# A new order of scores, transfers, splits and combined weights in a fused cross-attention and latent-attention kernel

### Which function is being tuned?

```python
x = x + xattn(layernorm(x), ctx)   # 16 heads of 96, 4 key/value heads; keys: 512 context rows + 32 own
x = x + latent_attn(layernorm(x))  # 32 heads; q = rms(x Wqa) Wqb; kv = rms(x Wkva) Wkvb; rope; causal
x = x + layernorm(x) @ W.T + bias

def xattn(latents, context):
    hidden = concatenate([context, latents], 1)
    q, k, v = latents @ Wq.T, hidden @ Wk.T, hidden @ Wv.T
    return softmax(q k.T / sqrt(96)) v @ Wo.T
```

### What does the change do?

Seven orders are altered; no arithmetic is. In the cross attention, the scores of a group come after the group's projection or output projection, and VectorE subtracts the low keys ahead of the maximum. The last batch's keys are all sent ahead of the last third of the output weights; GpSimd splits the attention halves ahead of the last four output weights; VectorE splits the last group ahead of the normalisation. In the latent attention, combinations stand between queries, latent scores, weighted latents and products in another order, combinations 6 and 7 use the banks of the latent scores and 8 that of the pair bank which the first product doesn't take. ScalarE's list of copies follows TensorE's new order; `absorbed_low(1)` is taken in two parts, and one transposition of the queries is moved ahead of a transposition of weights. Where the list of the diff has "...", these accompanying moves are left out.

```diff
@@ -291,7 +290,13 @@
-            return B_PAIR + p % 2 if p < HP else B_LAT + p % 2
+            if p < 6 or p == 8:
+                return B_PAIR + p % 2
+            return B_LAT + (p + (p > 8)) % 2
+
+        def pbank(t):
+
+            return B_PAIR + 1 - t
...
@@ -416,11 +421,10 @@
                     out_weights(1)
-                    keys(B - 1, par, 0, 2)
+                    keys(B - 1, par)
                     sp.wait_ge(s_q_low, B)
                     rope_save(2)
-                    keys(B - 1, par, 2, NK)
                 if left(b) == 1:
@@ -521,10 +525,10 @@
             each_batch(pool, beside)
-            wox_low(0, 10)
+            wox_low(0, 8)
             half_low(0)
             half_low(1)
-            wox_low(10, 12)
+            wox_low(8, 12)
...
@@ -959,14 +969,12 @@
                         high(b + 2, par, 2 * g + 1)
+                    if ahead and g >= 2:
+                        k_low(b + 2, par, g - 2)
                     if ahead and g == KV - 1:
-                        k_low(b + 2, par, 1)
+                        query_low(b + 2, par)
                     if more or g + 2 < KV:
                         largest_negated(n + 2, (g + 2) % KV)
-                    if ahead and g == 2:
-                        k_low(b + 2, par, 0)
-                    if ahead and g == KV - 1:
-                        query_low(b + 2, par)
                     if last and g >= 1:
@@ -983,20 +991,29 @@
                 batch(b, b % 2)
+            o_out(B - 1, KV - 1)
+            o_split(KV - 1)
             dve.wait_ge(s_rope_saved, 96)
             normalise(2, 0, 1)
-            o_out(B - 1, KV - 1)
-            o_split(KV - 1)
...
@@ -1097,38 +1116,41 @@
             dve.stream_shuffle(kpT[:, 2], kpT[:, 1], PARTNER).then_inc(s_key_partner, 1)
-            for q in range(2, 5):
-                rope(q)
+            rope(2)
+            rope(3)
+            rope(4)
+            combined_low(0)
+            combined_low(1)
             mask(0)
             mask(1)
-            for p in range(EARLY):
-                combined_low(p)
+            combined_low(2)
+            combined_low(3)
             rope(5)
             rope(6)
+            rope(7)
             total(0)
             total(1)
-            rope(7)
+            combined_low(4)
             back(0)
             back(1)
-            combined_low(EARLY)
             mask(2)
             mask(3)
+            combined_low(5)
             weighted_low(0)
-            combined_low(5)
+            combined_low(6)
+            combined_low(7)
             largest(2)
-            combined_low(6)
+            combined_low(8)
             largest(3)
-            combined_low(7)
-            combined_low(8)
             combined_low(9)
             combined_low(10)
+            combined_low(11)
             back(2)
             back(3)
-            combined_low(11)
             combined_low(12)
...
@@ -1312,23 +1334,25 @@
                         at = NK * KC + 2 * KC * g
-                        project(b + 1, 1 - par, at, at + KC)
-                        scores(b, par, g + 2)
-                        project(b + 1, 1 - par, at + KC, at + 2 * KC)
+                        if ahead:
+                            project(b + 1, 1 - par, at, at + 2 * KC)
+                            scores(b, par, g + 2)
+                        else:
+                            project(b + 1, 1 - par, at, at + KC)
+                            scores(b, par, g + 2)
+                            project(b + 1, 1 - par, at + KC, at + 2 * KC)
                     elif g >= 2 and ahead:
                         at = NK * KC // 2 * (g - 2)
-                        project(b + 2, par, at, at + 3)
+                        project(b + 2, par, at, at + 6)
                         scores(b + 1, 1 - par, g - 2)
-                        project(b + 2, par, at + 3, at + 6)
                     elif g >= 2 and more:
                             pe.wait_ge(s_v_out, NV * B - 1)
-                        wox(0, 4 * (g - 2), 4 * (g - 2) + 2)
+                        wox(0, 4 * (g - 2), 4 * (g - 2) + 4)
                         scores(b + 1, 1 - par, g - 2)
-                        wox(0, 4 * (g - 2) + 2, 4 * (g - 2) + 4)
                     elif g < 2:
+                        wox(0, 8 + 2 * g, 10 + 2 * g)
                         scores(b, par, g + 2)
-                        wox(0, 8 + 2 * g, 10 + 2 * g)
                     else:
@@ -1336,9 +1360,8 @@
             attended(B - 1, (B - 1) % 2, KV - 1)
-            wox(1, 2 * OG, 3 * OG)
+            wox(1, 2 * OG, OT)
             turn(1, B_PROJ, 0, 1)
-            wox(1, 3 * OG, OT)
@@ -1434,12 +1457,16 @@
-                if p >= 2:
+                if 2 <= p < 6 or p > 10:
                     pe.wait_ge(s_combined_low, p - 1)
+                if p == 8:
+                    pe.wait_ge(s_combined_low, 5)
+                if p in (9, 10):
+                    pe.wait_ge(s_combined_low, p - 2)
                 if p == 0:
                     pe.wait_ge(s_absorbed_low, 8)
-                if p == HP:
+                if p == 6:
                     pe.wait_ge(s_mla_masked, 4)
@@ -1468,10 +1495,13 @@
                 c = slice(P * t, P * t + P)
+                pe.wait_ge(s_weighted_low, 4 * h + 4)
+                if h == 0 and first == 0:
+                    pe.wait_ge(s_combined_low, 6 + 3 * t)
                 for p in range(HP * h + first, HP * h + last):
                     w, at = wc[p // 4], 2 * (p % 4)
-                    mm = three(ps[:, B_PAIR + t, :], (och[:, p, c], ocl[:, p, c]), (w[:, at, :], w[:, at + 1, :]),
+                    mm = three(ps[:, pbank(t), :], (och[:, p, c], ocl[:, p, c]), (w[:, at, :], w[:, at + 1, :]),
                                p == 0, p == NPAIR - 1)
...
@@ -1496,32 +1526,37 @@
             turn_keys()
-            for q in range(2, 5):
-                queries(q)
+            queries(2)
+            queries(3)
+            combine(0)
+            queries(4)
+            combine(1)
             latent_scores(0)
-            for p in range(EARLY):
-                combine(p)
+            combine(2)
+            combine(3)
             for q in range(5, NQUAD):
                 queries(q)
-            combine(EARLY)
+            combine(4)
             latent_scores(1)
+            combine(5)
             weighted(0)
-            for p in range(EARLY + 1, HP):
-                combine(p)
+            combine(6)
+            combine(7)
             combine(8)
+            product(0, 0, 0, 4)
             combine(9)
-            pe.wait_ge(s_weighted_low, 4)
-            product(0, 0, 0, 4)
+            product(0, 0, 4, 6)
             combine(10)
-            product(0, 0, 4, 6)
+            product(0, 0, 6, HP)
             combine(11)
-            product(0, 0, 6, HP)
+            product(0, 1, 0, 3)
             combine(12)
             weighted(1)
-            for n in range(3):
-                product(0, 1, (0, 3, 6)[n], (3, 6, HP)[n])
-                combine(13 + n)
-            pe.wait_ge(s_weighted_low, 8)
+            product(0, 1, 3, 6)
+            combine(13)
+            product(0, 1, 6, HP)
+            combine(14)
+            combine(15)
             for t in range(TT):
```

More of the change, by code:

```diff
@@ L57 @@
 HP = NPAIR // 2
-EARLY = 4
 PARTNER = [i ^ 16 for i in range(32)]
@@ L340, in context, with keys @@
                     sp.dma_start(raw[:, k, :], A["ctxT"][b][:, k, :]).then_inc(s_ctx[k], 16)
-            def keys(b, par, first=0, last=NK):
-                for j in range(first, last):
+            def keys(b, par):
+                for j in range(NK):
                     sp.wait_ge(s_k_out, NK * b + j + 1)
@@ L667, in softmax @@
                         wox_high(0, 2)
-                    if left(b) == 1 and g < 2:
-                        wox_high(4 * (g + 1), 4 * (g + 1) + 2)
+                    if left(b) == 1 and g == 0:
+                        wox_high(4, 6)
                     if not (first and g == 0):
@@ L689, in softmax @@
                     if left(b) == 1 and g == 2:
-                        wox_high(10, 12)
+                        wox_high(8, 12)
             each_batch(act, softmax)
@@ L769, in _ @@
             key_out()
-            for q in range(2, 5):
-                query_lat(q)
-            for p in range(EARLY):
-                combined_high(p)
+            query_lat(2)
+            query_lat(3)
+            combined_high(0)
+            query_lat(4)
+            combined_high(1)
+            combined_high(2)
+            combined_high(3)
             query_lat(5)
             latent_exps(0)
+            query_lat(6)
             latent_exps(1)
-            query_lat(6)
             query_lat(7)
-            combined_high(EARLY)
+            combined_high(4)
+            combined_high(5)
             weighted_high(0)
-            for p in range(EARLY + 1, 9):
-                combined_high(p)
+            combined_high(6)
+            combined_high(7)
```

(23 more changed lines are left out.)

### What does the profiler show before the change?

One profiled execution on the slowest core, in us unless ns is written; L12 is line 12 of the kernel. 1 busy time (PEld: TensorE's weight loads), 2 busy tenths in 40 slices (PEclk: granted clock), 3 DMA queues, 4 the chain that ended last, 5 costly groups with the idle time before them and its releaser, 6 DMA issues.

```text
span 367.8 us, 6414 instructions
## 1 busy us (share of the span) xinstructions
PE 350.3 (95%) x2370; PEld 302.1 (82%) x2370; DVE 207.0 (56%) x525; ACT 130.4 (35%) x272; POOL 93.1 (25%) x80
## 2 busy tenths in 40 slices
PE   8999999999999999999999999799999999689995
PEld 6899988999989989989989989688776968335583
DVE  4864564546446355454555554245847958875446
ACT  3331215443233232423324355633236325434300
POOL 1454710460500502302302655720000002231000
PEclk9999999999999999999999999999999999989999
DMA  7998438744854154244335559759369100700001
GB/s 250 380 271 200 128 102 206 215 127 114 298 157 108 47 171 117 47 136 119 91 110 159 175 177 291 292 246 324 130 230 396 62 2 2 287 0 2 0 0 57
DMA packets 29336, 57.24 MB, mean 156 GB/s; under 512 B 9600, under 2 KB 13312, under 8 KB 28032
## 3 DMA queue, kind: packets, MB, share of 16 engines
q1 hardware_dynamic: 26768, 54.67, 47.1%
q10 hardware_dynamic: 2544, 2.25, 2.1%
HBM read 37.11 MB, written 4.06 MB: 112 GB/s over the span
## 4 chain that ended last, share of the span: by engine, by line
PE 81%; DVE 8%; DMA 4%; ACT 2%; issue 2%; POOL 1%; SPq 0%; ACTq 0%; DVEq 0%; POOLq 0%
PE ps L1160 53%; PE ps L1286 6%; PE ps L1448 4%; PE ps L1306 3%; DMA kt<-kst 2%; DMA klat<-klst 2%; PE ps L1216 2%; PE ps L1357 2%; PE ps L1430 2%; PE ps L1288 1%; PE ps L1375 1%; PE ps L1414 1%; PE ps L1415 1%; ACT pr L647 1%; DVE kst L839 1%
## 5 line engine op out<-in xcount | busy, mean ns | idle before, releaser
L466 POOL TENSOR_TENSOR hl<-raw,hh 128x512 fp32r<-128x512 f32 x24 | 31.8, 1343 | 112.5 <-DVE hh L827 112.5
L647 ACT ACTIVATE pr<-ps,small 128x544 f32<-128x544 f32 x32 | 22.9, 715 | 81.2 <-PE ps L1307 81.2
L922 DVE RECIPROCAL small<-small 128x1 f32<-128x1 f32 x32 | 5.3, 164 | 73.1 <-ACT pr L647 73.1
L1160 PE MATMUL ps<-wvh,hh 128*128 128x384 f32 x128 | 44.8, 350 | 0.2 <-ACT v L608 0.2
L1160 PE MATMUL ps<-wvl,hh 128*128 128x384 f32 x128 | 43.2, 337 | 0.0
L1160 PE MATMUL ps<-wvh,hl 128*128 128x384 f32 x128 | 43.0, 336 | 0.0
L1160 PE MATMUL ps<-hh,wkh 128*128 128x512 f32 x84 | 34.1, 406 | 0.3 <-DVE hl L883 0.3
L1286 PE MATMUL ps<-pt,v 128*96 128x128 f32 x256 | 33.2, 273 | 0.0
L916 DVE TENSOR_REDUCE small<-ps 128x1 f32<-128x544 f32 x32 | 23.2, 725 | 17.5 <-PE ps L1160 16.5
L1160 PE MATMUL ps<-hl,wkh 128*128 128x512 f32 x84 | 33.0, 392 | 0.0
L1160 PE MATMUL ps<-hh,wkl 128*128 128x512 f32 x84 | 32.8, 391 | 0.0
(11 more groups left out here) (204 smaller groups left out, 790.4 us busy)
## 6 DMA issues: line engine op xcount, KB each, us to landing
wo<-in_wob SPq DMA_DIRECT2D x4, 2048.0 KB, 8.2
raw<-in_ctxT SPq DMA_DIRECT2D x28, 256.0 KB, 4.2
kt<-kst SPq DMA_DIRECT2D x16, 384.0 KB, 3.7
kt<-kst SPq DMA_DIRECT2D x16, 256.0 KB, 3.8
wq<-in_wqT SPq DMA_DIRECT2D x3, 1024.0 KB, 14.6
woxr<-in_woxT SPq DMA_DIRECT2D x3, 1024.0 KB, 7.1
wqb<-in_wqbn SPq DMA_DIRECT2D x1, 3072.0 KB, 11.0
kt<-kst SPq DMA_DIRECT2D x16, 128.0 KB, 3.6
```

What stands on the lines that cost most here:

```text
L466: pool.tensor_tensor(hl[par][:, k, :], raw[:, k, :], hh[par][:, k, :], ALU.subtract).then_inc(s_ctx_low, 1)
L647: act.activation(pr[:].rearrange("p (a k) -> p a k", a=2), ps[:, sbank(g):sbank(g) + 2, 0:HALF], ACT.Exp, bias=nm[:, g:g + 1], accum_out=r ...
L1160: mm = pe.matmul(o, w, m, start=first and i == 0, stop=last and i == 2)
```

### How long did it take before?

| | us |
|---|---|
| median of 3 runs | 371.0 (368.2 to 371.15) |
| the profiled execution's own time | 369.61 |
| its span in the trace | 367.8 |
| TensorE busy (matmul) | 350.3 (95%) |
| VectorE busy | 207.0 (56%) |
| ScalarE busy | 130.4 (35%) |
| GpSimd busy | 93.1 (25%) |

### Faster or slower?

The edit saved 2.8% of the run time.

| | before | after |
|---|---|---|
| median | 370.0 us (368.2 to 371.15, 4 runs) | 359.5 us (358.92 to 360.54, 4 runs) |
| the profiled execution's span | 367.8 us | 358.1 us |
| TensorE busy | 350.3 us (95%) | 347.0 us (97%) |
| chain of waits on TensorE | 81% | 88% |

The ratio is 0.9724, with a 95% interval of 0.967 to 0.9777: 2.8% faster. (The median of before holds one run more than the 371.0 us above.)

What follows compares the result with a forecast made beforehand. TensorE was taken to bound the kernel nearly everywhere; 5.0 us from the latent part and 2.0 from the cross attention gave 7 us, from 371 to 364. Since waits mostly come back in part, it took 364.5 us, range 361.5 to 369.

Steps and rivals of the forecast that it cites:

- 5.0 us in the latent part: Latent part: TensorE's waits 3.4, lower clock 1.7 and another wait 1.15 sum to 6.3 us, less 1.3, leaving 5.0.
- 2.0 us in the cross attention: End of cross attention: waits of 1.8, 1.5 and 1.0 us, 4.3 in all, answered by the change; counted as 2.0.
- A wait of 1.15 us ahead of the second latent scores: Latent part: 1.15 us lost ahead of the second latent scores, which wait for the last query's copies; counted as gain.
- 1.3 us for a wait ahead of the first product: Latent part: 1.3 of the 6.3 us left for a wait that stays ahead of the first product.
- The forecast's own rival: Last batch's groups: late softmax costs four to eight about 1 us each, combinations still wait; 375 us; over 1% slower: 0.05.

### Why the prediction missed: the cross attention's term was counted at a third of what it gave

The forecast was 364.5 us (361.5 to 369), from a gain of 5.0 us in the latent part and 2.0 us in the cross attention. Measured were 359.5 us and a gain of 10.5 us in the medians, 9.7 us in the spans. The direction was right, the size not.

**The main cause** of the gain is that TensorE's waits in two stages went: the latent part from the first query product on is 5.95 us shorter (71.09 to 65.14 us), and the end of the cross attention with the turn to the latent part 5.1 us (52.45 to 47.36 us). With the latent part's order alone put back the kernel took 365.95 us, and its last stage 70.99 us again. With the scores (and VectorE's maximum with them) alone put back it took 362.55 us, with the transfers and splits alone 362.83 us.

**The latent part, 5.0 us predicted, 5.95 measured.** The mechanism was as told in the main. TensorE had waited 3.4 us in three waits (0.55, 2.00 and 0.86 us) for low halves of combined weights, the longest because VectorE subtracted the weighted latents first; then eight matmuls took 3.66 us instead of 1.94 at a lower clock. A wait of 1.15 us ahead of the second latent scores was put down to the last query's copies; it was VectorE's rope of that query, which ended 0.10 us ahead of the scores, while ScalarE's copy had ended 1.38 us ahead of them. The change moves that rope, so the term stood all the same. With only the second half's order put back the stage took 69.54 us, so three banks for combinations 6 to 8 and the order of the products together carry 4.4 us. The earlier rope and combinations carry the other 1.5 by subtraction; no run had them alone. The prediction left 1.3 us for a wait ahead of the first product; it was 0.54 us.

**The cross attention, "I count 2.0", 5.9 measured.** This is the step that failed. The rows of before held 4.3 us of waits, and they were discounted by more than half for later scores and for waits that turn up elsewhere. No row stood behind the discount, and hardly anything turned up elsewhere: one wait of 0.2 us, in a group that grew by 0.42 us. The stages gave 0.84 us from 22 steady groups, 4.17 us from the last seven, and 0.92 us up to the latent projection, where VectorE's last split now stands ahead of the normalisation and TensorE's wait of 1.0 us for it is gone (this move was put back in no run). The forecast's own rival, that later scores would bring the softmax too late for the next transposes, did not come: the two groups of the last batch that have scores at their end take 3.80 and 3.78 us, against 4.76 and 4.77 before, and TensorE's list of waits has none for probabilities.

Three things made the term larger than its rows. First, the rows of these waits are too small: four groups with rows of 0.70, 1.52, 0.72 and 0.73 us became 0.90, 1.74, 0.96 and 0.99 us shorter. Second, the steady groups are 38 ns shorter each, though TensorE showed no wait in them: with the scores and the maximum put back they took 144.54 us again, against 143.70. Third, the wait of 0.7 us for ScalarE's copy of the transposed probabilities was not in the sum. Like the 1.5 us for GpSimd's half, it goes back to a stall of ScalarE: its copy of a weight into memory that the keys' staging held stood 3.79 us until the last keys had landed. With transfers and splits put back this stage was 3.28 us longer, with the transfer alone put back 0.0. So, with ScalarE's and GpSimd's weight splits in their new places, sending the last keys ahead of the weights adds nothing. Whether the transfer alone would have been enough with the old splits wasn't tried, nor were ScalarE's and GpSimd's splits put back apart. The two parts overlap: 2.04 us for the scores and 3.28 us for transfers and splits, each put back alone, are more than the 4.17 us that both gave.

**What the prediction left out: a loss of 1.6 us.** The diff also splits one subtraction of absorbed weights in two and takes the second part behind the second normalisation of the queries. The next absorbed product needs that bank, and TensorE waits 2.2 us for it, the longest wait of the kernel after. With the subtraction whole again the kernel took 356.93 us, a ratio of 0.9641 (0.9588 to 0.9694) to the kernel before; the stage from the latent projection to the queries went from 14.47 to 12.55 us, against 12.85 before. The prediction never priced this hunk. It hid part of the miss: without this loss the time would have been further still below the forecast.

**The clock.** In the kernel before, the granted clock is 0.58 from 324 to 328 us and 0.50 from 324 to 326, behind 2.9 us of idle time with four matmuls in it; full rate is 2.4 GHz, and the lower level is 1.2 GHz. After has no such stretch there. But its new wait of 2.2 us brings the lower level in some executions: in three of six traces with this wait the clock fell to 0.50 behind it, and the stage took 1.2 to 1.35 us more. The Trainium skill, "TensorE: Matmul & The Clock Gate", section "What's actually happening", says that "the default state is throttled, and activity releases the throttle"; the traces agree in that each of these falls stands behind idle time of TensorE. Why it fell in three and not in the other three stays open.

**The transfer.** In the kernel before, the last keys took 8.6 us to land behind 1 MB of weights and two saves of 512 KB on the same queue, and 4.3 us ahead of them in the kernel after. The Trainium skill, "DMA: Bandwidth & Descriptors", section "Queues, rings and completion order", has it that each DMA engine takes a ring's descriptors in ring order; these two landings agree.

### What carries over to other kernels?

When waits of a saturated engine are listed in a profile and the change lets each be met by work that doesn't depend on it, count them in full, and discount only by a wait that rows show to follow. Ask of every stall by its releaser what that releaser itself had stood for: here a 1.5 us wait of TensorE went back to ScalarE standing at a copy that reused memory; with that copy and GpSimd's splits behind it moved, the stall was gone even with the transfer as late as ever. Price each hunk of a change, the small ones too: the one left out of this prediction cost 1.9 us, a fifth of the gain.

### What did the runs show that was not expected?

- An order change in stages without any recorded wait was worth 38 ns per group: 144.54 against 143.70 us over 22 groups, the same in six traces with the new order (143.70 to 143.74) and in both with the old. Where inside the group it lies wasn't found: TensorE is recorded as busy throughout in both.
- A recorded wait of TensorE cost more than its row: the group from 250.65 to 255.42 us (4.77 us), with a wait of 0.73 us in it, became one of 3.78 us, 0.99 us shorter, with the same matmuls in it. The ends of matmuls are modelled, so the idle time ahead of the next one can come out too small; from start to start the wait took 0.97 us.
- The same wait of 2.2 us was followed by a lower clock in three traces and by the full clock in three others.
